# The update stage of a two-layer graph network: turns between GpSimd and VectorE, five replicated rows instead of eight, folds in four quarters of the array, blocks overlapped

## The chip, the cores and the metric

The kernel runs on one core of one Trainium2 chip. The metric is the device time of one execution in microseconds (us), from runs of the same program on the chip. Names of the engines: PE is TensorE (PEld its weight loads), DVE is VectorE, ACT is ScalarE, POOL is GpSimd, SP is SyncE, which here only issues DMAs. All data are fp32.

## The reference, cut to what matters

Two message-passing layers run over 6250 nodes (160 features: 64 scalars and 32 vectors of 3) and 206250 edges. The change touches only the last stage, the update of the second layer, which is a full tensor product of each node's features `x` with its aggregated messages `a`, plus a linear map and the residual:

```python
a0, a1 = _split(agg)                # 64 scalars, 32 vectors of 3
x0, x1 = _split(node_features)
out0 = (einsum('eu,ev,uvw->ew', x0, a0, wu000)
        + INV_SQRT3 * einsum('euk,evk,uvw->ew', x1, a1, wu110)) / sqrt(fan0)
out1 = (einsum('eu,evk,uvw->ewk', x0, a1, wu011)
        + einsum('euk,ev,uvw->ewk', x1, a0, wu101)) / sqrt(fan1)
ud0, ud1 = _lin(x0, x1, lu0, lu1)
return node_features + _merge(out0 + ud0, out1 + ud1)
```

## The kernel before, in words

`build` (L1847) runs nine stages one after the other: node normalisation, a first pass over the edges in windows, a second layer's normalisation, a pass over the edges by source, the transposed sums (`sums_transposed`) and last `update_nodes` (L1398). A stage starts when the one before has cleared its semaphores. Only `update_nodes` is changed.

`update_nodes` holds nodes along the free dimension. The 6272 padded nodes are 14 blocks of `B` = 448 nodes. The loop index `i` counts 7 pairs of blocks, `hb` the block in the pair, and each block takes `QS` = 8 steps `q` of four vector channels each; `s` is the running step (112 in all), and `k` its parity, by which the working tiles alternate. A step does this:

- **SP** (L1469 to L1486) loads `REP`, a ring of 4 slots. A slot holds 8 rows of 448 per partition: two of X0, three of X1, three of A1, each of the four channels' rows repeated over 32 partitions. A slot is filled again when steps `s-3` of DVE and POOL are over. Ahead of each block's first step, behind a wait for the step counter `used`, five DMAs load the block's own tiles `ND`, `NV`, `A0`, `A1`. Ahead of everything the same queue loads all weights (L1443 to L1452).
- **DVE** (L1527) forms `Z0` = X0 rows times `A0`, 1792 elements per partition from two SBUF operands; then (L1533) `ZC`, twice 1344 elements, each a PSUM bank (`pC`, `pB`) times three rows of `REP`.
- **POOL** (L1505) forms `Z1` = X1 rows times `A1`, 1344 elements from two SBUF operands. It waits for the slot and for `used`, not for DVE.
- **PE** runs `inner` for the next step (L1584, L1585: two 64-row matmuls that fill `pC` and `pB`), then `outer`: seven 64-column matmuls into `pU0` (L1599), which alternate between the two halves of the array's columns by `j = 7q + m`, and six 32-column folds of `ZC` into quarters 0, 1 and 2 of `pU1` (L1602). They all wait for `z_ready` (ZC) and `z1_ready` (Z1). At `q` = 7 the linear maps follow (L1605: 64 by 64; L1608: three of 32 by 32), the engine waits for its own last matmul (L1612), and ACT (L1560, L1561) copies `pU0` and `pU1` out; the next block's first `outer` waits for that copy (`u_ready`).
- In steps 1 to 7 of a pair, `turn` (L1624, L1625) transposes one tile of 128 nodes of the pair before into `pO`, of which there are two, and DVE's `output` (L1546) adds the residual, after the step's ZC. ACT stores seven tiles with one DMA (L1567).

Two lines say how the halves alternate and where the folds go:

```python
half = slice(S * (j % 2), S * (j % 2) + S)
last = nc.tensor.matmul(pU1[V * c:V * c + V, :], fold[:, :], ZC[:, k, m, c, :], ...
```

Of the kernel before, what the change touches and what calls it, by code (L numbers as in the profile page):

```python
# [11 lines left out]
P = 128  # L12
# [16 lines left out]
RING = 4  # L29
# [1368 lines left out]
def update_nodes(nc, io, scratch, RES, out):  # L1398
# [5 lines left out]
    with ExitStack() as ctx:  # L1404
# [5 lines left out]
        l0, l1 = sb("u_l0", [S, S]), sb("u_l1", [96, V])  # L1410
        fold = sb("u_fold", [P, V])
        both = sb("u_both", [P, S])
        ident = sb("u_ident", [96, 96])
        ND = sb("u_nd", [P, 2, B])
        NV = sb("u_nv", [96, 2, B])
        A0 = sb("u_a0", [P, 2, 2, B])
        A1 = sb("u_a1", [P, 2, 3, B])
        REP = sb("u_rep", [P, RING, 8, B])
# [4 lines left out]
        U1 = sb("u_u1", [96, 2, B])  # L1423
# [9 lines left out]
        bc_done, z_ready, z1_ready, used = sem("u_bc"), sem("u_z"), sem("u_z1"), sem("u_used")  # L1433
        u_done, u_ready, o_done, out_ready, out_out = sem("u_done"), sem("u_ready"), sem("u_o"), sem("u_out_ready"), sem("u_out")
# [7 lines left out]
        def _(sp):  # L1442
            sp.dma_start(w000[:, :, :].rearrange("p a b -> p (a b)"), io["wu000"]).then_inc(w_in, 16)  # L1443
            sp.dma_start(w110[:, :, :].rearrange("p a b -> p (a b)"), io["wu110"]).then_inc(w_in, 16)
            sp.dma_start(wbc[0:S, :, :].rearrange("p a b -> p (a b)"), io["wu011"]).then_inc(w_in, 16)
            sp.dma_start(wbc[S:P, :, :].rearrange("p a b -> p (a b)"), io["wu101"]).then_inc(w_in, 16)
            sp.dma_start(l0[:, :], io["lu0"]).then_inc(w_in, 16)
            for k in range(3):
                sp.dma_start(l1[V * k:V * k + V, :], io["lu1"]).then_inc(w_in, 16)  # L1449
            sp.dma_start(fold[:, :], io["fold"]).then_inc(w_in, 16)  # L1450
            sp.dma_start(both[:, :], io["both"]).then_inc(w_in, 16)
            sp.dma_start(ident[:, :], io["eye"]).then_inc(w_in, 16)  # L1452

# [15 lines left out]
            def body(i):  # L1469
                for hb in range(2):  # L1470
                    block = bass.ds(2 * i + hb, 1)

                    wait_from(sp, used, QS * (2 * i + hb - 1))
                    sp.dma_start(ND[0:S, hb, :], parts_in_rows("X0", block)).then_inc(nd_in[hb], 16)
                    sp.dma_start(ND[S:P, hb, :], parts_in_rows("A0", block)).then_inc(nd_in[hb], 16)
                    sp.dma_start(NV[:, hb, :], parts_in_rows("X1", block)).then_inc(nd_in[hb], 16)
                    sp.dma_start(flat(A0[:, hb, :, :]), quad("A0", block)).then_inc(nd_in[hb], 16)
                    sp.dma_start(flat(A1[:, hb, :, :]), quad("A1", block)).then_inc(nd_in[hb], 16)
# [9 lines left out]
            iterate(sp, NIT, body)  # L1488

        def rep_loaded(eng, i, hb, q):  # L1490
            n = QS * hb + q
            eng.wait_ge(rep_in[n % RING], 16 * 3 * (2 * QS // RING * i + n // RING + 1))

        @blk.gpsimd
        def _(pool):
            def body(i):
                for hb in range(2):
                    for q in range(QS):
                        s = 2 * QS * i + QS * hb + q
                        n = QS * hb + q  # L1500
                        if q == 0:
                            pool.wait_ge(nd_in[hb], 16 * 5 * (i + 1))
# [7 lines left out]
        def _(dve):  # L1510
# [4 lines left out]
            nc.vector.tensor_scalar(l1[:, :], l1[:, :], V ** -0.5, None, ALU.mult).then_inc(w_scaled, 1)  # L1515

            def body(i):
                for hb in range(2):
                    for q in range(QS):
# [3 lines left out]
                        if q == 0:  # L1523
                            dve.wait_ge(nd_in[hb], 16 * 5 * (i + 1))
                        rep_loaded(dve, i, hb, q)
                        wait_from(dve, used, s - 1)
                        nc.vector.tensor_tensor(  # L1527
                            Z0[:, k, :, :].rearrange("p (j v) n -> p j v n", j=2),
                            rep[:, 6:8, :].unsqueeze(2).to_broadcast([P, 2, 2, B]),
                            A0[:, hb, :, :].unsqueeze(1).to_broadcast([P, 2, 2, B]), ALU.mult)  # L1530
                        dve.wait_ge(bc_done, 2 * s + 2)  # L1531
                        for m, (bank, r) in enumerate(((pC[k], 0), (pB[k], 3))):
                            last = nc.vector.tensor_tensor(  # L1533
                                ZC[:, k, m, :, :], bank[:, :].unsqueeze(1).to_broadcast([P, 3, B]),
                                rep[:, r:r + 3, :], ALU.mult)
                        last.then_inc(z_ready, 1)
                        if 3 <= n < 3 + NSUB and not (isinstance(i, int) and i == 0):
                            output(i - 1, n - 3)

            def output(i, u):  # L1540
# [5 lines left out]
                nc.vector.tensor_tensor(OUT[:, u, :], pO[u % 2][:, :],  # L1546
# [417 lines left out]
```

## Time and profile before

| what | us |
|---|---|
| runs shown | 5972.2, 5981.98, 5982.05 (median 5981.98) |
| the profiled execution's own time | 5981.25 |
| its span (first to last instruction) | 5979.1 |
| update stage, from its first DMA issue to the end | 5174.06 to 5979.1 |

The span is 2.15 us shorter than the execution's own time; what is worked out from the trace is set against 5981.25.
### The profile page before, as it was taken

To read this page: it belongs to the slowest core of one execution; us is meant where nothing else is said; L and a number is where in the kernel's file an instruction comes from. 1 tells how busy PE (TensorE), PEld (TensorE's weight loads), DVE (VectorE), ACT (ScalarE), POOL (GpSimd) and SP (SyncE) were. 2 spreads that over 40 slices of the span, in tenths; PEclk is the share of its full clock that TensorE was granted. 3 is DMA by queue.
4 is the path that set the end of the run, shared out by engine and by line. 5 is a ranking of instruction groups with operands and counts; after the bars stand their busy time and mean duration, and the time that the engine had idled before them with its cause. 6 is when DMAs were issued, how large, how long until landed. Compare 5 with 4: busy or idle time off the path is not lost. (4 is left out here: it accounts for less than half of the span.)

```text
span 5979.1 us, 107336 instructions
## 1 busy us (share of the span) xinstructions
PE 4055.1 (68%) x30886; PEld 2473.2 (41%) x30886; DVE 3760.4 (63%) x10102; ACT 775.3 (13%) x2216; POOL 3597.1 (60%) x3384
## 2 busy tenths in 40 slices
PE   7388877777788776974444445544445377698998
PEld 4144444444444444743333344433334377432322
DVE  6367777677767765545555555555555433389998
ACT  1011111111111112421111111111111100000000
POOL 0377777777777773017777777777777600164443
PEclk9999999999999997557778777778777799899999
DMA  4356555655555555345555565555555499898986
GB/s 169 108 178 189 179 179 179 190 180 179 187 183 181 182 186 158 123 144 181 181 179 179 181 182 179 176 178 181 180 178 179 154 424 422 319 313 298 302 295 232
DMA packets 517439, 1220.13 MB, mean 204 GB/s; under 512 B 111576, under 2 KB 299946, under 8 KB 491548
## 3 DMA queue, kind: packets, MB, share of 16 engines
q1 hardware_dynamic: 296164, 895.13, 43.9%
q0 software_dynamic: 158672, 282.68, 16.2%
q10 hardware_dynamic: 62514, 41.13, 2.3%
q8 instruction: 56, 0.92, 0.1%
q14 instruction: 33, 0.27, 0.0%
HBM read 841.85 MB, written 376.76 MB: 204 GB/s over the span
## 5 line engine op out<-in xcount | busy, mean ns | idle before, releaser
L1091 POOL DMA_INDIRECT m_table<-e_ms,e_rows x1616 | 1609.9, 996 | 511.8 <-issue 449.4
L523 POOL DMA_INDIRECT e_g<-h_table,e_src x1616 | 1580.0, 978 | 497.6 <-issue 476.1
L99 DVE TENSOR_TENSOR e_pr<-e_pW,e_g 128x128 f32<-128x128 f32 (+1 forms) x4848 | 1042.8, 292 | 592.6 <-DMA e_g<-h_table,e_src 464.5
L1137 PE MATMUL e_pR<-e_bin,e_rest 128*128 128x200 bf16 x808 | 241.9, 299 | 1066.3 <-DVE e_hit L1182 1064.5
L602 PE MATMUL e_pW<-e_fc,e_hid 128*128 128x448 f32 x1616 | 754.0, 594 | 0.0
L1147 PE MATMUL e_pM<-e_yw,e_oh 128*128 128x160 f32 x3232 | 675.6, 364 | 11.9 <-DVE e_oh L1189 11.9
L1505 POOL TENSOR_TENSOR u_z<-u_rep,u_a 128x1344 f32<-128x1344 f32 x112 | 380.8, 3400 | 400.3 <-PE u_pU L1602 283.6
L1137 PEld LDWEIGHTS e_pR<-e_bin,e_rest 128*128 128x128 bf16 x808 | 83.5, 103 | 1240.9 <-DVE e_hit L1182 1238.3
L1147 PEld LDWEIGHTS e_pM<-e_yw,e_oh 128*128 128x128 f32 x3232 | 584.1, 237 | 14.8 <-issue 12.2
L615 PE MATMUL e_pS<-e_pr,e_st 128*32 128x160 f32 x12928 | 538.1, 306 | 14.4 <-DVE e_pr L99 13.9
L615 PEld LDWEIGHTS e_pS<-e_pr,e_st 128*32 128x32 f32 x12928 | 379.5, 111 | 335.3 <-issue 239.1
L1113 ACT ACTIVATE e_ms<-e_pM 128x640 f32<-128x640 f32 x404 | 284.6, 704 | 1789.1 <-DMA m_table<-e_ms,e_rows 1395.2
L593 PE MATMUL e_pH<-e_es,e_fc 128*128 128x512 f32 x404 | 261.2, 733 | 366.0 <-DMA e_es<-in_es 362.4
L1189 DVE SCALAR_TENSOR_TENSOR e_oh<-e_rel,e_node,e_attr 128x512 f32<-128x512 f32 x404 | 301.1, 745 | 271.5 <-issue 259.2
L602 PEld LDWEIGHTS e_pW<-e_fc,e_hid 128*128 128x128 f32 x1616 | 326.9, 209 | 296.0 <-issue 281.3
L1599 PE MATMUL u_pU<-u_z,u_w 128*64 128x448 f32 x1568 | 368.1, 556 | 56.6 <-DVE u_zc L1533 54.3
L1205 DVE TENSOR_SCALAR e_rows<-e_place,e_spare 128x4 int32<-128x4 f32 x404 | 101.6, 251 | 465.8 <-DMA m_table<-e_ms,e_rows 444.9
L1527 DVE TENSOR_TENSOR u_z<-u_rep,u_a 128x1792 f32<-128x1792 f32 x112 | 366.8, 3275 | 39.8 <-DMA u_rep<-a_table 18.4
L1303 PE MATMUL n_pS<-n_mb,n_oh 128*64 128x160 f32 x3724 | 280.8, 311 | 116.3 <-DVE n_oh L1284 116.3
L1182 DVE TENSOR_TENSOR e_hit<-e_pR,e_bin 128x200 f32<-128x200 f32 x808 | 290.1, 359 | 46.2 <-PE e_pR L1131 42.1
L1303 PEld LDWEIGHTS n_pS<-n_mb,n_oh 128*64 128x64 f32 x3724 | 263.5, 142 | 132.1 <-DVE n_oh L1284 87.8
L1284 DVE TENSOR_TENSOR n_oh<-n_mb,n_lanes 128x1216 f32<-128x1216 f32 x98 | 139.7, 1426 | 264.5 <-DMA n_mb<-m_table 264.5
(182 smaller groups left out, 5157.0 us busy)
## 6 DMA issues: line engine op xcount, KB each, us to landing
m_table<-e_zero SPq DMA_DIRECT2D x100, 1529.5 KB
n_mb<-m_table SPq DMA_DIRECT2D x98, 1529.5 KB
e_rel<-rel_row SPq DMA_DIRECT2D x202, 512.0 KB
e_attr<-in_attr_row SPq DMA_DIRECT2D x202, 500.0 KB
u_rep<-x_table SPq DMA_DIRECT2D x112, 672.0 KB
u_rep<-a_table SPq DMA_DIRECT2D x112, 672.0 KB
e_es<-in_es SPq DMA_DIRECT2D x202, 256.0 KB
u_rep<-x_table SPq DMA_DIRECT2D x112, 448.0 KB
```

Of the source, the lines that this page charges most:

```text
L99: mult = lambda o, a, b: nc.vector.tensor_tensor(o, a, b, ALU.mult)
L523: nc.gpsimd.indirect_dma_start(G[:, 2 * k + g, t, :], None, scratch["H0"], bass.IndirectOffsetOnAxis(ap=src[:, k, tile:tile + 1], axis=0)) ...
L602: nc.tensor.matmul(pW[pair][:, :], hid[:, k, P * pair:P * pair + P], fc2[:, :], start=True, stop=True).then_inc(w_done, 1)
L615: last = nc.tensor.matmul(pS[g][WIN * c:WIN * c + WIN, :], ST[:, k, GT * g + t, c, :], taken(pr, c), start=(t == 0), stop=False, skip_grou ...
L1091: nc.gpsimd.indirect_dma_start(scratch["M"], bass.IndirectOffsetOnAxis(ap=rows[:, j, t:t + 1], axis=0), MS[:, j, t, :], None).then_inc(sen ...
L1137: nc.tensor.matmul(both_tiles, rest[:, :], pair(g, half), start=False, stop=True, skip_group_check=True)
L1147: last = nc.tensor.matmul(pM[g][:, t // 2, D * (t % 2):D * (t % 2) + D], OH[:, g, P * t:P * t + P], YW[:, k, g, :], start=True, stop=True)
L1189: nc.vector.scalar_tensor_tensor(OH[:, g, :], rel[:, k, g, :], node[:, :], attr[:, k, g, :], ALU.is_equal, ALU.mult).then_inc(oh_ready, 1)
L1303: last = nc.tensor.matmul(pS[n % 2][HALF * b:HALF * b + HALF, :], OH[:, n % 2, b, q, :], MB[:, n % SLOTS, b, q, 0:D], start=(q == 0), stop ...
L1505: nc.gpsimd.tensor_tensor(Z1[:, n % 2, :, :], REP[:, n % RING, 0:3, :], A1[:, hb, :, :], ALU.mult).then_inc(z1_ready, 1)
L1527: nc.vector.tensor_tensor(Z0[:, k, :, :].rearrange("p (j v) n -> p j v n", j=2), rep[:, 6:8, :].unsqueeze(2).to_broadcast([P, 2, 2, B]), A ...
L1599: nc.tensor.matmul(pU0[half, :], w, z, start=(j < 2), stop=(j >= 7 * QS - 2), skip_group_check=True)
```

## The change

- **Turns.** DVE signals `z0_ready` after Z0; POOL waits for it before Z1; DVE's next Z0 waits for `z1_ready`.
- **Five rows.** `REP` loses its three A1 rows. The weights `wu011` are laid out the other way round, so that the second ZC multiplies `pB` with the block's own `A1`, which is already in SBUF, and each step has a fold matrix of its own for it.
- **Order on PE.** The halves alternate by `m % 2`; the seven 64-column matmuls are split by waits, four behind `z0_ready`, three behind `z1_ready`, then the folds behind `z_ready`. The folds go to quarters 2, 3, 0, 1, 2, 3, so that the last 64-column matmul (columns 0 to 63) is followed by folds in columns 64 to 127. The linear maps use quarters 2, 3, 1.
- **Blocks overlapped.** `pU0` is doubled, `pO` is single. The `inner` of the next pair's first step is issued before the last `outer` of a pair; the engine no longer waits for its own last matmul. ACT copies `pU1` first. The block tiles are loaded (six DMAs) at `q` = 3 of the block before.
- **Weights.** Their 11 DMAs are issued from ACT's queue instead of SP's.
- **Output.** DVE's `output` stands between Z0 and ZC; `turn` of tile `u` waits for the output of tile `u-1`.

The diff, cut to its core:

```diff
-        REP = sb("u_rep", [P, RING, 8, B])
+        REP = sb("u_rep", [P, RING, 5, B])
...
-        pU0, pU1 = pb("u_pU0", [P, B]), pb("u_pU1", [96, B])
+        pU0, pU1 = [pb(f"u_pU0{k}", [P, B]) for k in range(2)], pb("u_pU1", [P, B])
...
-        pO = [pb(f"u_pO{k}", [P, D]) for k in range(2)]
+        pO = pb("u_pO", [P, D])
...
         def _(sp):
-            sp.dma_start(w000[:, :, :].rearrange("p a b -> p (a b)"), io["wu000"]).then_inc(w_in, 16)
...
                         wait_from(sp, z_ready, s - 3)
                         wait_from(sp, z1_ready, s - 3)
-                        sp.dma_start(flat(REP[:, slot, 6:8, :]), repeat("X0", q, block)).then_inc(rep_in[slot], 16)
+                        sp.dma_start(flat(REP[:, slot, 3:5, :]), repeat("X0", q, block)).then_inc(rep_in[slot], 16)
                         sp.dma_start(flat(REP[:, slot, 0:3, :]), repeat("X1", q, block)).then_inc(rep_in[slot], 16)
-                        sp.dma_start(flat(REP[:, slot, 3:6, :]), repeat("A1", q, block)).then_inc(rep_in[slot], 16)
+                        if q == 3 and (hb == 0 or more):
+                            nodes(i + hb, 1 - hb)
...
                         wait_from(pool, used, s - 1)
+                        pool.wait_ge(z0_ready, s + 1)
                         nc.gpsimd.tensor_tensor(Z1[:, n % 2, :, :], REP[:, n % RING, 0:3, :], A1[:, hb, :, :], ALU.mult).then_inc(z1_ready, 1)
...
                         wait_from(dve, used, s - 1)
+                        wait_from(dve, z1_ready, s)
                         nc.vector.tensor_tensor(
                             Z0[:, k, :, :].rearrange("p (j v) n -> p j v n", j=2),
...
+                            A0[:, hb, :, :].unsqueeze(1).to_broadcast([P, 2, 2, B]), ALU.mult).then_inc(z0_ready, 1)
                         if 3 <= n < 3 + NSUB and not (isinstance(i, int) and i == 0):
                             output(i - 1, n - 3)
+                        dve.wait_ge(bc_done, 2 * s + 2)
+                        for m, (bank, by) in enumerate(((pC[k], rep[:, 0:3, :]), (pB[k], A1[:, hb, :, :]))):
...
+                def summed(m):
+                    half = slice(S * (m % 2), S * (m % 2) + S)
...
+                def folded(m, c, place, first):
+                    r = slice(V * place, V * place + V)
+                    return nc.tensor.matmul(pU1[r, :], fold[:, q if m else QS, :], ZC[:, k, m, c, :],
...
+                pe.wait_ge(z0_ready, s + 1)
...
+                for m in range(4):
+                    summed(m)
+                pe.wait_ge(z1_ready, s + 1)
+                for m in range(4, 7):
+                    summed(m)
                 pe.wait_ge(z_ready, s + 1)
...
+                folded(0, 0, 2, True)
+                folded(0, 1, 3, True)
+                folded(0, 2, 0, True)
+                folded(1, 2, 1, True)
+                folded(1, 0, 2, False)
+                last = folded(1, 1, 3, False)
...
-                        last.then_inc(u_done, 1)
-                        pe.wait_ge(u_done, 2 * i + hb + 1)
-                    pe.sem_inc(used, 1)
...
-                wait_from(pe, out_ready, before(i, u))
+                wait_from(pe, out_ready, i * NSUB + u)
...
                     if n + 1 < len(steps):
                         inner(i, *steps[n + 1])
+                    elif more:
+                        inner(i + 1, *steps[0])
                     outer(i, hb, q)
```

How the order of instructions moves is shown at three places.

PE at the end of a pair of blocks, before: the last two steps, the linear maps, and the next pair's first two `inner` (`u_pC`, `u_pB`).

```order
L1584 MATMUL u_pC<-u_nd,u_wbc 128x448
L1585 MATMUL u_pB<-u_nd,u_wbc 128x448
L1599 MATMUL u_pU<-u_z,u_w 64x448 x7
L1602 MATMUL u_pU<-u_zc,u_fold 32x448 x6
L1599 MATMUL u_pU<-u_z,u_w 64x448 x7
L1602 MATMUL u_pU<-u_zc,u_fold 32x448 x6
L1605 MATMUL u_pU<-u_nd,u_l 64x448
L1608 MATMUL u_pU<-u_nv,u_l 32x448 x3
L1584 MATMUL u_pC<-u_nd,u_wbc 128x448
L1585 MATMUL u_pB<-u_nd,u_wbc 128x448
L1584 MATMUL u_pC<-u_nd,u_wbc 128x448
L1585 MATMUL u_pB<-u_nd,u_wbc 128x448
```

PE at the same place in the changed kernel (L1595, L1596 are `inner`, L1606 the 64-column matmuls, L1610 the folds):

```order
L1595 MATMUL u_pC<-u_nd,u_wbc 128x448
L1596 MATMUL u_pB<-u_nd,u_wbc 128x448
L1606 MATMUL u_pU<-u_z,u_w 64x448 x7
L1610 MATMUL u_pU<-u_zc,u_fold 32x448 x6
L1595 MATMUL u_pC<-u_nd,u_wbc 128x448
L1596 MATMUL u_pB<-u_nd,u_wbc 128x448
L1606 MATMUL u_pU<-u_z,u_w 64x448 x7
L1610 MATMUL u_pU<-u_zc,u_fold 32x448 x6
L1631 MATMUL u_pU<-u_nd,u_l 64x448
L1634 MATMUL u_pU<-u_nv,u_l 32x448 x3
L1595 MATMUL u_pC<-u_nd,u_wbc 128x448
L1596 MATMUL u_pB<-u_nd,u_wbc 128x448
```

One `inner` has moved ahead of the last `outer`; the numbers and shapes of the matmuls are the same.

DVE in a step with an `output`, before and then changed (L1527 and L1529 are Z0, L1533 and L1537 ZC, L1546 and L1547 the output):

```order
L1527 TENSOR_TENSOR u_z<-u_rep,u_a 128x1792
L1533 TENSOR_TENSOR u_zc<-u_pC,u_rep 128x1344
L1533 TENSOR_TENSOR u_zc<-u_pB,u_rep 128x1344
L1546 TENSOR_TENSOR u_out<-u_pO,residual_kept 128x160
L1527 TENSOR_TENSOR u_z<-u_rep,u_a 128x1792
```

```order
L1529 TENSOR_TENSOR u_z<-u_rep,u_a 128x1792
L1547 TENSOR_TENSOR u_out<-u_pO,residual_kept 128x160
L1537 TENSOR_TENSOR u_zc<-u_pC,u_rep 128x1344
L1537 TENSOR_TENSOR u_zc<-u_pB,u_a 128x1344
L1529 TENSOR_TENSOR u_z<-u_rep,u_a 128x1792
```

The output has moved from behind ZC to between Z0 and ZC, and the second ZC reads `u_a` instead of `u_rep`.

SP's queue at the start of the changed stage; before, the 11 weight DMAs and five block DMAs stood ahead of the first `u_rep`:

```order
L1463 DMA u_nd<-x_table 64x1x448
L1464 DMA u_nd<-a_table 64x1x448
L1465 DMA u_a<-a_table 128x1x896
L1466 DMA u_a<-a_table 128x1x1344
L1467 DMA u_nv<-x_table 64x1x448
L1468 DMA u_nv<-x_table 32x448
L1478 DMA u_rep<-x_table 128x1x896
L1479 DMA u_rep<-x_table 128x1x1344
```

The weight DMAs have left the queue for ACT's, the block's `u_nv` is two DMAs, and a step's `u_rep` is two DMAs instead of three.

## Rows read from the trace of the kernel before

**Rows 1.** Stretches: length, busy (count) of PE PEld DVE ACT POOL, clock, DMA, GB/s
```profile
5181.00:5200.00 19.00, 3.35 (x8) 1.27 (x8) 2.35 (x5) 0.00 (x0) 0.00 (x0) 0.50 0.91 293
5529.20:5639.10 109.90, 100.39 (x524) 32.50 (x524) 102.95 (x56) 1.94 (x4) 50.41 (x16) 1.00 0.90 301
```

**Rows 2.** Timeline of DVE, POOL and PE around two steps of the fifth pair
```profile
5601.61 4.03 DVE L1527 TENSOR_TENSOR u_z<-u_rep,u_a 128x1792 f32<-128x1792 f32 x1
5605.56 1.54 DVE L1533 TENSOR_TENSOR u_zc<-u_pC,u_rep 128x1344 f32<-128x1344 f32 x1
5608.49 3.12 DVE L1527 TENSOR_TENSOR u_z<-u_rep,u_a 128x1792 f32<-128x1792 f32 x1
...
5600.73 3.04 POOL L1505 TENSOR_TENSOR u_z<-u_rep,u_a 128x1344 f32<-128x1344 f32 x1 [3.85 <-PE u_pU L1602]
...
5601.74 3.22 PE L1599 MATMUL u_pU<-u_z,u_w 128*64 128x448 f32 x14 [0.17 <-DVE u_zc L1533]
```

**Rows 3.** Timeline of DVE and POOL in the first pair of blocks
```profile
5218.83 2.03 DVE L1527 TENSOR_TENSOR u_z<-u_rep,u_a 128x1792 f32<-128x1792 f32 x1 [0.77 <-PE u_pU L1602]
...
5218.87 4.90 POOL L1505 TENSOR_TENSOR u_z<-u_rep,u_a 128x1344 f32<-128x1344 f32 x1 [0.83 <-PE u_pU L1602]
```

**Rows 4.** Chain that ended last, first pair: start, duration, what
```profile
5284.80 3.15 PE u_pU L1599 x14
5287.95 1.63 PE u_pU L1602 x12
...
5290.54 3.15 PE u_pU L1599 x14
```

**Rows 5.** Timeline of PE and PEld in the second step (odd q)
```profile
5215.78 0.92 PE L1599 MATMUL u_pU<-u_z,u_w 128*64 128x448 f32 x3
...
5216.53 0.54 PE L1599 MATMUL u_pU<-u_z,u_w 128*64 128x448 f32 x1
5217.00 0.15 PEld L1602 LDWEIGHTS u_pU<-u_zc,u_fold 128*32 128x32 f32 x6 [0.70 <-issue]
```

**Rows 6.** Timeline of PE: linear maps and the next pair; a turn and what follows
```profile
5300.04 0.96 PE L1605 MATMUL u_pU<-u_nd,u_l 64*64 64x448 f32 x2
...
5302.23 0.61 PE L1584 MATMUL u_pC<-u_nd,u_wbc 64*128 64x448 f32 x1 [0.35 <-PE u_pU L1608]
...
5539.77 0.43 PE L1624 MATMUL u_pO<-u_both,u_u 128*128 128x64 f32 x2
...
5540.38 0.64 PE L1584 MATMUL u_pC<-u_nd,u_wbc 64*128 64x448 f32 x1
```

**Rows 7.** Start of the stage: timeline of SP's queue
```profile
5174.06 0.35 SPq L1443 DMA_DIRECT2D u_w<-in_wu  x1
...
5180.37 0.65 SPq L1474 DMA_DIRECT2D u_nd<-x_table  x1
```

**Rows 8.** Start of the stage: chain that ended last
```profile
5185.66 14.75 DMA u_rep<-a_table
...
5200.50 2.03 DVE u_z L1527
...
5205.56 5.78 PE u_pU L1599 x14
```

**Rows 9.** End of the stage, chain
```profile
5964.54 0.91 PE u_pU L1608 x6
...
5968.96 0.34 DVE u_out L1546
...
5969.34 0.69 PE u_pO L1624 x2
5970.03 0.48 PE u_pO L1625 x2
...
5973.96 0.33 DVE u_out L1546
```

**Rows 10.** DMA issues of the stage: tiles, queue, count, KB each
```profile
u_rep<-a_table SPq DMA_DIRECT2D x112, 672.0 KB
```

More of the change, by code:

```diff
@@ L1442, in _ @@
         def _(sp):
-            sp.dma_start(w000[:, :, :].rearrange("p a b -> p (a b)"), io["wu000"]).then_inc(w_in, 16)
[L1444 to L1452, printed above, removed]
             def repeat(name, q, block):
@@ L1590, in outer @@
                 k = (QS * hb + q) % 2
+                def summed(m):
+                    half = slice(S * (m % 2), S * (m % 2) + S)
+                    w, z = (w000[:, 4 * q + m, :], Z0[:, k, m, :]) if m < 4 else (w110[:, q, :], Z1[:, k, m - 4, :])
+                    nc.tensor.matmul(pU0[hb][half, :], w, z, start=(q == 0 and m < 2), stop=(q == QS - 1 and m == 5), skip_group_check=True)
+                def folded(m, c, place, first):
+                    r = slice(V * place, V * place + V)
+                    return nc.tensor.matmul(pU1[r, :], fold[:, q if m else QS, :], ZC[:, k, m, c, :],
+                                            start=(q == 0 and first), stop=(q == QS - 1 and place == 0), skip_group_check=True)
@@ L1591, in outer @@
+                pe.wait_ge(z0_ready, s + 1)
+                if q == 0:
+                    wait_from(pe, u0_ready, 2 * i + hb - 1)
+                for m in range(4):
[3 more added lines that the diff above has]
+                    summed(m)
                 pe.wait_ge(z_ready, s + 1)
-                pe.wait_ge(z1_ready, s + 1)
                 if q == 0:
-                    wait_from(pe, u_ready, 2 * i + hb)
-                for m in range(7):
-                    j = 7 * q + m
-                    half = slice(S * (j % 2), S * (j % 2) + S)
-                    w, z = (w000[:, 4 * q + m, :], Z0[:, k, m, :]) if m < 4 else (w110[:, q, :], Z1[:, k, m - 4, :])
-                    nc.tensor.matmul(pU0[half, :], w, z, start=(j < 2), stop=(j >= 7 * QS - 2), skip_group_check=True)
@@ L1600, in outer @@
-                for m in range(2):
-                    for c in range(3):
-                        last = nc.tensor.matmul(pU1[V * c:V * c + V, :], fold[:, :], ZC[:, k, m, c, :],
-                                                start=(q == 0 and m == 0), stop=False, skip_group_check=True)
+                    wait_from(pe, u1_ready, 2 * i + hb)
+                folded(0, 0, 2, True)
+                folded(0, 1, 3, True)
+                folded(0, 2, 0, True)
+                folded(1, 2, 1, True)
@@ L1604, in outer @@
+                folded(1, 0, 2, False)
+                last = folded(1, 1, 3, False)
                 if q == QS - 1:
-                    nc.tensor.matmul(pU0[0:S, :], l0[:, :], ND[0:S, hb, :], start=False, stop=True, skip_group_check=True)
-                    for c in range(3):
+                    nc.tensor.matmul(pU0[hb][0:S, :], l0[:, :], ND[0:S, hb, :], start=False, stop=True, skip_group_check=True)
+                    for c in quarter:
                         r = slice(V * c, V * c + V)
@@ L1626, in turn, with body @@
+                nc.tensor.matmul(pO[:, S:D], flat1[:, tile_cols(u)], ident[:, :], start=True,
                                  stop=True).then_inc(o_done, 1)
-            def body(i):
-                steps = [(hb, q) for hb in range(2) for q in range(QS)]
-                inner(i, *steps[0])
+            steps = [(hb, q) for hb in range(2) for q in range(QS)]
+            def body(i, more=True):
                 for n, (hb, q) in enumerate(steps):
@@ L1637, in body @@
                         turn(i - 1, n - 1)
-            iterate(pe, NIT, body, 2)
+            inner(0, *steps[0])
+            for i in range(2):
+                body(i)
+            with pe.Fori(2, NIT - 1) as i:
+                body(i)
+            body(NIT - 1, False)
             for u in range(NSUB):
```

98 lines of the change are left out of this document (55 added, 43 removed).

## The prediction

> **What bounds the kernel now.** I read the stretches of the stage first, then the timeline of its three working engines, then the chain of waits.
>
> The stretch of one whole pair of blocks [rows 1] lasts 109.9 us; PE is busy for 100.4 of it, DVE for 103.0, POOL for 50.4, at a full clock (1.00) and with the DMA engines at 0.90. Two engines are almost full, so the question is which of them waits for the other, and on what.
>
> The timeline tells it [rows 2]. ZC takes 1.54 us. Z0 takes 4.03 us at 5601.61 and 3.12 at 5608.49, but 2.03 in the first pair [rows 3]. The reason is POOL's Z1: it started at 5600.73 and took 3.04, to 5603.77, and Z0 ended at 5605.64, 1.87 later. Z0 did nothing until Z1 was over. In the first pair it is the other way round: Z0 starts 0.04 before Z1, takes its 2.03, and Z1 takes 4.90, which is 2.03 less the 0.04, plus 2.91. So the two instructions with two SBUF operands exclude each other, and whichever starts first makes the other wait. ZC, with one operand in PSUM, excludes nothing: those last 2.91 us of Z1 ran beside the ZC that follows Z0. When POOL is the loser, nobody notices: the step then lasts 5.74 us from one `outer` to the next [rows 4] and PE has no gap in it. When DVE loses, ZC is late and PE waits for it: from 5601.61 to 5608.49, Z0 to Z0, a step takes 6.88 [rows 2]. Over the pair the mean is (109.9 - 3.7 - 4.3) / 16 = 6.4, the linear maps and turns priced below taken off.
>
> The PE step of 5.74 us is 3.15 for seven 64-column matmuls, 1.63 for six folds and 0.96 for `inner` [rows 4]. The first of these is four slots of 0.75 (two matmuls share a slot, the seventh is alone in its own) and about 0.15; the folds are two slots and 0.13. **PE's step is the floor under everything that the turns can give back.**
>
> **Does the new order shorten PE's step?** It puts folds for columns 64 to 127 behind a 64-column matmul in columns 0 to 63, so that they could run beside it. The trace of before holds this very case, mirrored. In a step of odd `q` the seventh matmul lies in columns 64 to 127, and the next fold goes to quarter 0. In [rows 5] the last two matmul instructions of the low half start by 5215.78 and are over some 0.37 later; the seventh's second instruction starts at 5216.53 and lasts a slot half, to 5216.9. Quarter 0 has then been free for about 0.75 us, yet its weights are loaded at 5217.00, after the seventh is through, and the loader idles 0.70 ahead of it. So a 32-column matmul did not start beside a 64-column one. I take the step as unchanged at 5.74: the new order has four slots of 64 columns and two of 32, as before. The Trainium skill, page "TensorEngine Tiling (Array Packing)", section "Tiling Modes" (its key properties), says the same: "Changing tiling mode (not just tile) drains the TensorE". By that rule this part is worth nothing.
>
> **The turns.** After the change DVE and POOL alternate by semaphore. Their loop is Z0 2.03, Z1 3.04 and two handovers. No row shows a handover between these two; the nearest are DVE to PE, 0.04 (output ends 5969.30, PE starts 5969.34 [rows 9]), and the 0.17 of [rows 2]. I take 0.1: 2.03 + 3.04 + 0.2 = 5.27. DVE's own work in a step is 2.03, 2.93 for two ZC (5605.56 to 5608.49 [rows 2]) and at most 0.34 for an output [rows 9], 5.3 in all. Both are under 5.74, so PE has no cause to wait, and the 6.4 us steps become 5.74. What is late next is nothing but PE.
>
> **Sum for PE**, from the first `outer` to the last linear map. Before: 5205.56 [rows 8] to 5965.45 [rows 9], 759.9 us. After: 112 outers of 3.15 + 1.63 = 535.4; 110 `inner` behind the first outer at 0.96 = 105.6; 14 sets of linear maps at 1.84 (5300.04 to 5302.23 less the 0.35 of idling [rows 6]) = 25.8; 42 turns at 0.61 (5539.77 to 5540.38 [rows 6]) = 25.6; the first outer's 64-column matmuls at half clock, 5.78 instead of 3.15 [rows 8], 2.6. Together 695.0, so **64.9 us less**. This holds the overlap of blocks too: the waits at a block's end are simply absent from the sum, since `inner` runs ahead and the copy of `pU0` has a bank of its own. The copy of `pU1` is hidden behind the next step's `inner` and 64-column matmuls, 4.1 us.
>
> **Waits added on PE.** Each outer gets two more semaphore waits. Where Z0 and Z1 are long done I cost them at nothing; if each stopped the array as the wait in [rows 2] did, 0.17, they would take 112 x 2 x 0.17 = 38 us back. I take nothing, since in the first pair two waits per outer (for ZC and Z1, already met) leave steps of 5.74 without a gap [rows 4]. 38 is the bound above.
>
> **DMA.** A step loses 672 KB of 1792 [rows 10]. At 0.90 busy the DMA engines did not set the pace of the pair, so this pays only at the start. The six block DMAs stand behind the fourth step's rows in SP's queue and are needed four steps later, some 23 us; hidden.
>
> **Start.** The first Z0 begins at 5200.50, when the third row DMA lands [rows 8]. Lower bound of the gain: 672 KB less at 293 GB/s [rows 1], 2.3 us. Upper bound: that and the 6.3 us in which SP issued weights before the first block DMA (5174.06 to 5180.37 [rows 7]), 8.6. The weights share the engines from ACT's queue and DVE needs them all, so I take 5, the middle. A loss I leave out: even 2 MB of weights at half of 293 GB/s take 14 us from 5174, and are in well before 5200. Further, the first outer no longer waits for ZC: it starts 0.1 after Z0's end, not at 5205.56, 3.0 earlier. Start: **8 us less** (5 to 12).
>
> **End.** With one `pO`, the last turns go in single file: 1.17 for both transposes, 0.34 for the output and 0.04 twice, 1.6 us [rows 9], six times after the first output, 9.5 us; before, from the first output's end to the last's, 5969.30 to 5974.29, 5.0. **4.5 us more** (3 to 5).
>
> 64.9 + 8 - 4.5 = 68.4. The profiled execution took 5981.25, so the forecast is **5913 us**; the median of the runs, 5981.98, is 0.7 higher, which changes nothing.
>
> **Rivals.**
>
> *The tiles do run side by side.* Against it: [rows 5]. For it: that was a fold in the low half beside a high one, and the new order is the mirror image. Then the seventh matmul shares a slot with two folds, the four last folds share one, a slot of 0.75 and a switch of 0.14 go, and the step is 4.85. PE's sum falls by 112 x 0.89 to 595; the loop of DVE and POOL, 112 x 5.27 = 590, is then as long, and the two together come to some 600. 95 less than the forecast: **5818**. Chance 13%. The Trainium skill, page "TensorE: Matmul & The Clock Gate", section "Part 3: Packing small matmuls — row/col tiling", stands on this side: "Each 32×32 tile of the array can hold a different weight set and compute on a different output slice", with no word of a drain. Rows 5 speak against reading it so across widths.
>
> *The added waits are paid*, 38 us as above: **5951**. Chance 8%.
>
> *Slower: Z1 beside ZC.* The turns put Z1 wholly beside ZC in every step. If that pair excluded each other as well, a step would be 2.03 + 2.93 + 3.04 and handovers, 8.1 us, 112 of them 907 against 759.9: **about 6125**. It decides from a Z1 of 4.7 us on: 112 steps of 2.03 + 4.7 + 0.2 are as long as the stage now, with start and end. Against it: in [rows 3] Z1 ran its last 2.91 us beside two ZC and was not stretched by them. Chance 3%.
>
> *The turns change nothing*, because PE loses as much elsewhere: I see no row for it; 1%.
>
> **How the numbers follow.** The forecast has 75%. Its own range: start 12 and end 3 give 5907, and the runs shown reach 10 below their median, so 5898 at the low end; the 38 us of waits with a start of 5 and an end of 5 give 5954, rounded to 5955. That leaves out the side-by-side case and the slower one, 16%. A measurement of this kernel can tell about 0.2%, 12 us. Faster by more: forecast, side by side, waits, together 95%; within: 2%; slower: 3%.
>
> **What would show it.** In the changed profile: Z0 at a mean of 2.0 us, not 3.3, and POOL's Z1 at 3.0 without a stretched one; 3.15 us from the first 64-column matmul of a step to its first fold; pairs of blocks of 99.8 us (16 x 5.74 + 2 x 1.84 + 7 x 0.61) and PE without gaps; the chain almost all PE. A fold loaded while the seventh matmul runs, and pairs near 86 us, would make the prediction wrong on one side; gaps of PE ahead of the fifth or the first matmul of a step, or Z1 above 3.1, on the other.

## The result and the profile after

| | median, us | runs, us |
|---|---|---|
| before | 5982.01 | 5972.2 to 5986.49 (4) |
| changed | 5895.33 | 5874.6 to 5913.78 (4) |

The ratio is 0.9856, 95% interval 0.9821 to 0.9891: the changed kernel is faster by 86.7 us. The profiled execution took 5895.09, its span is 5893.3. The forecast was 5913 with a low end of 5898; the median lies 17.7 under the one and 2.7 under the other.

The traces show two different things in this. The update stage, from its first DMA issue (5154.63) to the end, takes 738.7 us instead of 805.0, 66.4 less; 68.4 was forecast. The other 19.4 us of the spans' difference of 85.8 lie ahead of it, in code that the change doesn't touch.

**The update stage.** Its stretches, as in [rows 1]:

```profile
5154.00:5181.00 27.00, 1.25 (x4) 0.84 (x6) 2.95 (x7) 0.00 (x0) 0.00 (x0) 0.50 0.94 292
5529.20:5628.70 99.50, 99.50 (x525) 32.09 (x525) 80.95 (x55) 1.96 (x4) 48.91 (x16) 1.00 0.71 221
```

A pair of blocks lasts 99.5 us (forecast 99.8) and PE is busy for all of it; DVE has fallen from 103.0 to 81.0. The DMA engines, 0.90 busy before, have room. From Z0 to Z0 sixteen steps later the pairs take 91.6, 98.7 and four times 99.5; before, 96.6, then 109.4 to 111.3. Timeline of all engines in two steps, to be held against [rows 2] (the 1.70 of the folds and the 3.22 are ends as modelled; the starts count):

```profile
5503.54 3.22 PE L1606 MATMUL u_pU<-u_z,u_w 128*64 128x448 f32 x14
5503.86 2.02 DVE L1529 TENSOR_TENSOR u_z<-u_rep,u_a 128x1792 f32<-128x1792 f32 x1
...
5505.97 3.06 POOL L1505 TENSOR_TENSOR u_z<-u_rep,u_a 128x1344 f32<-128x1344 f32 x1 [2.14 <-DVE u_z L1529]
5506.04 1.55 DVE L1537 TENSOR_TENSOR u_zc<-u_pC,u_rep 128x1344 f32<-128x1344 f32 x1
5506.69 0.16 PEld L1610 LDWEIGHTS u_pU<-u_zc,u_fold 128*32 128x32 f32 x8 [0.70 <-issue]
5506.69 1.70 PE L1610 MATMUL u_pU<-u_zc,u_fold 128*32 128x448 f32 x12
...
5507.50 1.55 DVE L1537 TENSOR_TENSOR u_zc<-u_pB,u_a 128x1344 f32<-128x1344 f32 x1
...
5508.31 0.43 PE L1644 MATMUL u_pO<-u_both,u_u 128*128 128x64 f32 x2
...
5508.93 0.64 PE L1595 MATMUL u_pC<-u_nd,u_wbc 64*128 64x448 f32 x1
...
5509.06 2.02 DVE L1529 TENSOR_TENSOR u_z<-u_rep,u_a 128x1792 f32<-128x1792 f32 x1
...
5509.88 3.22 PE L1606 MATMUL u_pU<-u_z,u_w 128*64 128x448 f32 x14
```

Z0 takes 2.02, then POOL starts Z1 and DVE its two ZC beside it, and neither is stretched. The first fold starts 3.15 us after the first 64-column matmul, exactly as before [rows 4]: no fold began beside the seventh. This step has a turn (5508.31 to 5508.93, 0.62), hence 6.34 from 5503.54 to 5509.88; without one it is 5.73. The groups of the stage say the same over all 112 steps (columns: busy us, mean ns; idle before, releaser). First PE's 64-column matmuls before:

```profile
L1599 PE MATMUL u_pU<-u_z,u_w 128*64 128x448 f32 x1568 | 368.1, 556 | 56.6 <-DVE u_zc L1533 54.3 <-ACT u_u L1561 1.2
```

and in the changed kernel these, the folds, Z1 and Z0:

```profile
L1606 PE MATMUL u_pU<-u_z,u_w 128*64 128x448 f32 x1568 | 360.9, 546 | 1.3 <-POOL u_z L1505 1.3
L1610 PE MATMUL u_pU<-u_zc,u_fold 128*32 128x448 f32 x1344 | 190.1, 547 | 0.0
L1505 POOL TENSOR_TENSOR u_z<-u_rep,u_a 128x1344 f32<-128x1344 f32 x112 | 342.4, 3057 | 372.4 <-DVE u_z L1529 372.4
L1529 DVE TENSOR_TENSOR u_z<-u_rep,u_a 128x1792 f32<-128x1792 f32 x112 | 226.9, 2025 | 123.3 <-PE u_pU L1610 48.2 <-PE u_pU L1634 34.6 <-DMA u_rep<-x_table 33.5
```

Before, PE waited 54.3 us in all for ZC; now it waits once for Z1, 1.3 us in the first step, and never for ZC. DVE waits for PE, not the other way round.

**Ahead of the stage.** In `middle_nodes`, the node stage between the two passes over the edges, the windows read (length; busy and count of PE, PEld, DVE, ACT, POOL; granted clock; DMA share; GB/s), first before:

```profile
2395.00:2425.00 30.00, 30.00 (x103) 23.22 (x103) 14.50 (x45) 11.79 (x50) 0.00 (x0) 0.50 0.33 112
2425.00:2455.00 30.00, 26.17 (x91) 19.91 (x90) 14.81 (x55) 13.62 (x57) 0.00 (x0) 0.50 0.28 90
```

and in the changed kernel:

```profile
2391.00:2421.00 30.00, 25.26 (x139) 19.36 (x138) 20.65 (x70) 19.01 (x77) 0.00 (x0) 0.84 0.56 193
2421.00:2451.00 30.00, 26.18 (x109) 20.00 (x108) 20.26 (x68) 16.78 (x66) 0.00 (x0) 0.67 0.47 157
2451.00:2481.00 30.00, 30.00 (x107) 23.78 (x107) 14.52 (x45) 13.13 (x56) 0.00 (x0) 0.50 0.37 127
```

The instructions are the same. Before, the granted clock stays at the lower level, 1.2 GHz (0.50 in every window of the stage); in this execution it rose to the higher, 2.4 GHz, for some 30 of the 60 us from 2391 to 2451, as the 0.84 and 0.67 work out. Why it rose in the one and not in the other is not shown. The stage, from the table load ahead of its first copy (L806) to its last copy (L996), took 276.8 us instead of 296.5: 19.7, which is the rest of the difference.

### The profile page after: what moved, and what is told of

Same layout as the page of the kernel before. It is cut to its first block and busy times, and to the rows that moved or that the text cites. A ratio compares the mean times of both kernels' runs of the same rounds, so it can differ in the third digit from the quotient of the medians.

```text
span 5893.3 us, 107135 instructions
## 1 busy us (share of the span) xinstructions
PE 4031.9 (68%) x30886; PEld 2466.3 (42%) x30886; DVE 3626.1 (62%) x10103; ACT 775.4 (13%) x2216; POOL 3560.2 (60%) x3384
## 5 line engine op out<-in xcount | busy, mean ns | idle before, releaser
L1147 PEld LDWEIGHTS e_pM<-e_yw,e_oh 128*128 128x128 f32 x3232 | 594.3, 241 | 13.7 <-issue 11.0
L1505 POOL TENSOR_TENSOR u_z<-u_rep,u_a 128x1344 f32<-128x1344 f32 x112 | 342.4, 3057 | 372.4 <-DVE u_z L1529 372.4
L1606 PE MATMUL u_pU<-u_z,u_w 128*64 128x448 f32 x1568 | 360.9, 546 | 1.3 <-POOL u_z L1505 1.3
L1529 DVE TENSOR_TENSOR u_z<-u_rep,u_a 128x1792 f32<-128x1792 f32 x112 | 226.9, 2025 | 123.3 <-PE u_pU L1610 48.2
```

What stands on the lines that cost most here:

```text
L1147: last = nc.tensor.matmul(pM[g][:, t // 2, D * (t % 2):D * (t % 2) + D], OH[:, g, P * t:P * t + P], YW[:, k, g, :], start=True, stop=True)
L1606: nc.tensor.matmul(pU0[hb][half, :], w, z, start=(q == 0 and m < 2), stop=(q == QS - 1 and m == 5), skip_group_check=True)
```

## The experiments

Theory, after the result: the update stage gained what was forecast, by the turns and by PE's later waits; what came on top is the clock of `middle_nodes`, which differs from execution to execution whatever the kernel. Lengths by stage, from the profile of each run (update stage from its first DMA issue; pairs are Z0 to Z0, range over the second to the sixth):

```
run                        span    middle  update  first pair  later pairs   runs' median
before                     5979.1  296.5   805.0    96.6       109.4-111.3   5982.01
changed                    5893.3  276.8   738.7    91.6        98.7-99.5    5895.33
e1  changed again          5903.7  287.3   738.9    91.4        98.8-99.5    5909.25
e2  halves swapped         5914.3  297.0   739.3    91.6        98.9-99.5    5902.94
e3  no turns               5917.3  297.2   740.3    91.3        99.5-101.6   5900.67
e4  all 32 columns         5850.2  297.5   680.6    89.1        89.2-92.4    5848.48
e5  joint waits            5930.5  297.4   745.2    95.2        99.4-100.8   5914.90
e6  joint waits, no turns  5964.4  296.9   789.8    95.1       106.6-108.3   5951.08
e7  before, with turns     5925.6  296.6   766.4    96.6       103.0-105.6   5942.32
e8  eight rows             5876.0  241.1   756.1   101.8       100.1-100.9   5916.61
e9  changed, filler        5846.9  224.2   738.9    91.4        99.1-99.5    5841.65
e10 before, filler         5904.4  226.4   804.3    97.9       107.5-111.2   5903.18
e11 e4, loads spread       5764.4  242.6   647.6    86.5        85.4-85.8    5792.74
e12 e11 with filler        5745.5  224.3   648.5    86.5        85.4-85.8    5747.71
```

The update stage repeats within 0.9 us where its code is the same; the middle stage, unfilled, ranges over 56. Span less both is 4877.5 before, 4877.9 in the changed kernel, and 4862.6 to 4887.9 over all.

The lengths are those of one profiled execution each; the medians are of four to nineteen runs that spread by some 30 us and more (without filler), so they can't tell apart versions that differ by a few us. They also don't follow the lengths exactly. Against the runs of before beside them, e1 to e8 gained 3 to 26 us less by their medians than their update stages are shorter than 805.0; the first measurement gained 20 more, e11 2 more, the pair with filler (e9, e10) 4 less. The runs that were not profiled have no lengths by stage, so where this comes from is open.

**The changed kernel again (e1), unedited.**

> The changed kernel once more. Theory (the update stage gained 66 us, and the other 19 of the profiled difference lie in the unchanged middle stage, whose clock was half throughout before and partly full after): the update stage lasts 738 to 740 us again, whatever the total; the total follows the clock of the middle stage, 5875 to 5915. Rival (the change shortens the earlier stages too): the middle stage, first aggregate copy to the last Y copy, is again about 277 us and not 296.

Median 5909.25 (5876.72 to 5915.88), ratio 0.9898 (0.9843 to 0.9953) against runs of before with a median of 5961.98. The update stage came out at 738.9 again; the middle one at 287.3, between the two values of the first pair of traces. By the medians the same code, unedited, now gained 52.7 us, where the first measurement gave 86.7: the one lies as far under the forecast of 68.4 as the other above it.

**Fold order (e2).** The halves are swapped, so that the seventh matmul lies in columns 64 to 127 and the first fold in the same half.

```diff
-                    half = slice(S * (m % 2), S * (m % 2) + S)
+                    half = slice(S * ((m + 1) % 2), S * ((m + 1) % 2) + S)
```

> The seventh 64-column matmul moved into the half into which the next folds go, so that nothing can run side by side. Theory (a fold never starts beside a 64-column matmul): 3.15 us from the first 64-column matmul to the first fold, pairs of blocks of 99.1 us, stage 738.7, all as in the changed kernel within 1 us. Rival (they do run side by side and the trace hides it): 0.9 us more in each of 112 steps, a stage some 100 us longer.

Update stage 739.3, the first fold still 3.15 after the first matmul:

```profile
5551.67 3.22 PE L1606 MATMUL u_pU<-u_z,u_w 128*64 128x448 f32 x14
5554.82 1.70 PE L1610 MATMUL u_pU<-u_zc,u_fold 128*32 128x448 f32 x12
```

So the new fold order is worth nothing.

**All tiles 32 columns wide (e4).** Each 64-column matmul becomes two:

```diff
+                    for p in range(2):
+                        r = slice(S * (m % 2) + V * p, S * (m % 2) + V * p + V)
+                        nc.tensor.matmul(pU0[hb][r, :], w[:, V * p:V * p + V], z, start=(q == 0 and m < 2),
+                                         stop=(q == QS - 1 and m == 5), skip_group_check=True)
```

> Each 64-column matmul of the changed kernel split into two of 32 columns, so that all matmuls of an outer have one width; same arithmetic. Theory (only the change of width keeps folds from running beside the seventh matmul): five slots instead of six and one switch less, an outer of 3.9 us instead of 4.78; the loop of VectorE and GpSimd, 2.03 + 3.05 and two handovers of 0.1 to 0.15, 5.35, is then the bound, pairs of 86 to 88 us, a stage 75 to 90 us shorter. Rival (twice the instructions make issue or weight loads the bound, or the loop of the turns costs more than its parts): pairs of 95 us or more, no gain or a loss.

Median 5848.48, ratio 0.9785 (0.9727 to 0.9843). Timeline of Z0 and Z1, and of PE in one step (L1607 the summing matmuls, L1612 the folds):

```profile
5541.33 2.02 DVE L1529 TENSOR_TENSOR u_z<-u_rep,u_a 128x1792 f32<-128x1792 f32 x1 [0.23 <-POOL u_z L1505]
...
5543.43 3.06 POOL L1505 TENSOR_TENSOR u_z<-u_rep,u_a 128x1344 f32<-128x1344 f32 x1 [2.14 <-DVE u_z L1529]
...
5546.53 2.02 DVE L1529 TENSOR_TENSOR u_z<-u_rep,u_a 128x1792 f32<-128x1792 f32 x1 [0.24 <-POOL u_z L1505]
...
5546.55 1.32 PE L1607 MATMUL u_pU<-u_z,u_w 128*32 128x448 f32 x10
5547.34 0.55 PE L1612 MATMUL u_pU<-u_zc,u_fold 128*32 128x448 f32 x2
5547.70 0.54 PE L1607 MATMUL u_pU<-u_z,u_w 128*32 128x448 f32 x2
5547.72 1.30 PE L1612 MATMUL u_pU<-u_zc,u_fold 128*32 128x448 f32 x10
```

Here a fold starts at 5547.34 while the second instructions of the seventh matmul are still to come, at 5547.70: tiles of one width do run side by side, into different banks. With e2 and the unchanged 3.15 this bears out the rule that the prediction cited (the Trainium skill, "TensorEngine Tiling (Array Packing)", "Tiling Modes"): it is the change of width that keeps them apart. A step is now 5.20 us (Z0 at 5541.33 and 5546.53), and it is bound by the turns: 2.02 + 3.06 and 0.12 for both handovers, where I had taken 0.2. The stage is 58 us shorter than the changed kernel's, and not the expected 75 to 90: the pairs take longer than 16 such steps (83.2), since DVE waited 41.7 us in the stage for replicated rows (us in total, times, longest):

```profile
DVE u_z L1529 <- DMA u_rep<-x_table: 41.7, 14, 3.8
```

**The turns, and PE's waits (e3, e5, e6).** e3 takes out the two waits that make DVE and POOL alternate; e5 puts all three waits of PE ahead of the first matmul, as before the change; e6 does both.

```diff
-                        pool.wait_ge(z0_ready, s + 1)
-                        wait_from(dve, z1_ready, s)
```

```diff
                 pe.wait_ge(z0_ready, s + 1)
+                pe.wait_ge(z1_ready, s + 1)
+                pe.wait_ge(z_ready, s + 1)
...
-                pe.wait_ge(z1_ready, s + 1)
...
-                pe.wait_ge(z_ready, s + 1)
```

> The changed kernel without the two waits that make GpSimd and VectorE take turns. Theory (the turns are the main part of the gain): Z0 waits for Z1 again, its mean rises from 2.03 to about 3.3 us, pairs after the first take 104 to 108 us instead of 99.1, the stage is 30 to 60 us longer. Rival (the overlap of blocks made the gain, and the loss to the lock is hidden): pairs stay at 99 to 100 and the stage within 5 us.

> The changed kernel with its turns, but PE waits for Z0, Z1 and ZC together ahead of the first 64-column matmul, as before the change. After the run without turns kept pairs of 99 us, the theory is: either the turns or the split waits alone keep PE from waiting. Then pairs stay at 99.1 us and the stage at 739. Rival (the split waits alone made the gain): PE waits for ZC again, pairs of 104 us or more, a stage over 770.

> Both undone: no turns, and PE waits for all three products together. Theory (one of the two is needed): Z0 loses to Z1 with ZC and PE behind it, pairs after the first of 104 to 108 us, a stage of 770 to 800. Rival (the overlap of blocks, the place of the output or the fewer rows did it): pairs of 99 to 100, a stage under 745.

My belief that the turns carry the gain fell with e3: update stage 740.3, 1.6 more. Its Z0 was stretched (mean 3.10), and it did not matter:

```profile
5683.89 2.79 DVE L1527 TENSOR_TENSOR u_z<-u_rep,u_a 128x1792 f32<-128x1792 f32 x1
...
5681.76 3.05 POOL L1504 TENSOR_TENSOR u_z<-u_rep,u_a 128x1344 f32<-128x1344 f32 x1 [2.67 <-PE u_pU L1608]
...
5682.54 3.22 PE L1604 MATMUL u_pU<-u_z,u_w 128*64 128x448 f32 x14
...
5688.27 3.22 PE L1604 MATMUL u_pU<-u_z,u_w 128*64 128x448 f32 x14
```

Since PE needs only Z0 for its first matmuls, ZC may come late, and the step is still 5.73. Nor are the split waits needed where there are turns: e5 gives 745.2, 6.5 more. Without either, e6, the stage takes 789.8 (15.2 less than before; by the medians, ratio 0.9995, 0.9962 to 1.0027, no difference is clear), and the wait that [rows 2] show is back:

```profile
5678.84 4.89 DVE L1527 TENSOR_TENSOR u_z<-u_rep,u_a 128x1792 f32<-128x1792 f32 x1 [0.51 <-PE u_pU L1632]
...
5678.82 3.03 POOL L1504 TENSOR_TENSOR u_z<-u_rep,u_a 128x1344 f32<-128x1344 f32 x1 [5.53 <-PE u_pU L1632]
...
5687.04 3.19 PE L1604 MATMUL u_pU<-u_z,u_w 128*64 128x448 f32 x14 [1.03 <-DVE u_zc L1535]
```

So turns and split waits are two cures for one ill, worth 51.1 us together (789.8 - 738.7); the first to be put in takes 45 to 50 of it, the second 1.6 to 6.5.

**The turns alone on the kernel before (e7).** The same two waits and the signal behind Z0.

> The kernel before with the turns alone. Theory: no step waits for a Z0 that stands behind Z1; steps of 5.74, and what is left of the loss is the end of each block: pairs of 103 to 105 us, a stage of 765 to 775 instead of 805. Rival (turns do nothing by themselves): 109.9 and 805.

Update stage 766.4, 38.6 less than before; median ratio 0.9968 (0.9946 to 0.999), which is 6 to 32 us and so less than the trace says. By the traces the other 27.7 of the 66.4 need the rest of the change. No run takes the overlap of blocks, the place of the output or the weights' queue by itself, so how the 27.7 divide is open; the next run prices the rows in the changed kernel.

**Eight rows in the changed kernel (e8).** The three A1 rows are loaded as before, and not used.

```diff
+                        sp.dma_start(flat(REP[:, slot, 5:8, :]), repeat("A1", q, block)).then_inc(rep_in[slot], 16)
```

> The changed kernel with the three A1 rows loaded into the ring again, where nothing reads them; same arithmetic. Theory (the transfers never set the pace of a pair): pairs of 99.1 to 99.5 us, the first Z0 2 to 4 us later, a stage of 740 to 745. Rival (the DMA engines at 0.90 were a bound that the trace puts down to others): pairs of 104 us or more and waits of VectorE for the rows, a stage of 775 or more.

Both theories missed: 756.1, 17.5 more. Z0 first starts 28.0 after the first DMA issue instead of 26.0; the first pair takes 101.8 instead of 91.6; each later one only 0.8 to 1.4 more. The group of Z0 in the stage has 70.2 us of waiting for rows, where the changed kernel has 33.5:

```profile
L1530 DVE TENSOR_TENSOR u_z<-u_rep,u_a 128x1792 f32<-128x1792 f32 x112 | 226.8, 2025 | 141.3 <-DMA u_rep<-a_table 70.2 <-PE u_pU L1611 31.3 <-PE u_pU L1635 29.7
```

So the five rows are worth some 17 us here, mostly in the first pair; I had counted them at the start alone. With eight rows and the shorter steps the DMA engines are 0.91 busy over the first pair and 0.96 in a later one (5460 to 5560), 0.71 with five.

**A filler for the clock (e9, e10).** In `middle_nodes` alone, ahead of each turn of PE, matmuls that the turn overwrites:

```diff
+                wait_from(pe, at_ready, n)
+                for _ in range((12, 2, 1)[min(u, 2)]):
+                    nc.tensor.matmul(pT[:, 0, :], ident[:, :], ident[:, :], start=True, stop=True)
                 pe.wait_ge(copied, n + 1)
                 pe.wait_ge(combined, n + 1)
-                wait_from(pe, at_ready, n)
```

> The changed kernel with filler matmuls in the middle stage alone (the second layer's normalisation between the two passes over the edges): 128x128 matmuls into the bank that the transposes overwrite, 12 ahead of the first tile of a block, 2 ahead of the second, 1 ahead of each other, so that TensorE doesn't idle there. The update stage is untouched. Theory (the run-to-run spread, and all of the profiled difference beyond 66 us, is the clock of the middle stage): its granted clock is near 1.00 for most of it instead of 0.50, it takes at most 245 us instead of 277 to 297, the update stage stays at 738 to 740, the span falls to 5865 or less and the runs lie within 15 us of each other. Rival (the spread comes from elsewhere): the middle stage is short or long as it may be, and the runs still lie 30 us or more apart. If the filler doesn't raise the clock, it adds about 9 us of TensorE a block at half clock, some 60 us, and the middle stage takes 340 to 360.

> The kernel before with the same filler in the middle stage. Theory: middle stage as in the changed kernel with filler, to 5 us; update stage 803 to 807; the difference between the two filled kernels is the update stage's alone, 64 to 69 us by spans and by medians. Rival (part of the gain lies in other stages): the two differ by 80 us or more, as the first measurement of the change had it (86.9).

One window of that stage in the changed kernel with filler:

```profile
2421.00:2451.00 30.00, 28.22 (x194) 23.73 (x192) 23.86 (x81) 21.60 (x89) 0.00 (x0) 1.00 0.56 192
```

The clock is at its higher level there, and the stage takes 224.2 and 226.4 us in the two kernels. The runs now lie within 11 us of each other for the changed kernel (5837.79 to 5848.75) and 15 for the one before (seven runs, 5898.56 to 5913.63), against 41 for the changed kernel's eight runs without filler (5874.6 to 5915.88) and 57 for the ten runs of before measured beside these, on the same chip (5921.27 to 5978.31). Most of the spread was that stage's clock. The two filled kernels differ by 65.4 in the update stage and by 61.5 in the medians; by spans 57.5. The last two are below the 64 to 69 that I expected: the stages outside of both took 10.2 us more in e9 than in e10. What makes those vary by this much stays open.

**A better version (e11, e12).** e4 with the six block loads spread over four steps; then that with the filler.

```diff
-                        if q == 3 and (hb == 0 or more):
-                            nodes(i + hb, 1 - hb)
+                        if 3 <= q <= 6 and (hb == 0 or more):
+                            nodes(i + hb, 1 - hb, ((0, 1), (2,), (3,), (4, 5))[q - 3])
```

> All matmuls of the outer step 32 columns wide (each 64-column matmul as two 32-column ones, as in the run before with that edit), and the six block loads spread over four steps (two, one, one, two) instead of all behind the fourth step's rows. Theory (the pairs of 92 us there are 86 to 87 and 37 us of waits of VectorE on replicated rows, because 1.5 MB of block loads go ahead of the rows in SyncE's queue): the waits on the rows fall under 10 us, the pairs to 87 to 89, the update stage from 680.6 to 650 to 660. Rival (the DMA engines have no room left at a step of 5.2 us, so that the wait only moves to other steps): waits of 30 us and more remain, pairs of 91 to 93, update stage 675 to 685.

> Both edits together: 32-column matmuls with spread block loads in the update stage, filler matmuls in the middle stage. If the two stages don't touch each other, the changed kernel with filler alone (5841.65) less what the update stage gave up between the two traces (738.9 - 647.6 = 91.3) gives 5750; middle stage 222 to 228, update stage 646 to 650, runs within 16 us of each other. Rival (the filler only helped by chance of the run, or costs the following stages): 5770 or more, or runs over 30 us apart.

Waits of DVE in e11's update stage (us in total, times, longest):

```profile
DVE u_z L1531 <- POOL u_z L1507: 21.1, 69, 0.8
...
DVE u_z L1531 <- DMA u_rep<-x_table: 0.4, 1, 0.4
```

The 41.7 us of waits for rows in e4 are 0.4: the loads had stood in SP's queue ahead of the rows of the next steps, and behind one such set, whose last load was issued at 5382.37 in e4, the DMA engines were 0.99 busy from 5380 to 5400, though 0.71 over 5300 to 5850. The pairs fell to 85.4, more than expected, the stage to 647.6; median 5792.74, ratio 0.9738 (0.9693 to 0.9783). e12 has a median of 5747.71 (5742.66 to 5756.85), where 5750 came out of the sum, ratio 0.9629 (0.9595 to 0.9663): it is 219 us below the runs of before beside it, and 148 and 162 below the changed kernel's medians of 5895 and 5909.

## Why the prediction came out as it did

**PE's step, the floor: right.** 5.73 against 5.74, no gain from the fold order (e2), pairs of 99.5 against 99.8. From the first `outer` (5182.98) to the last linear map (5875.09) it is 692.1 us against 695.0: the first seven matmuls took 4.63 (5182.98 to 5187.61) and not the 5.78 of [rows 8], and 0.01 a step makes another 1.1; the last 0.6 is not traced. The 5.78 were priced at half clock; here the granted clock was 1.00 from 5183 on (before, 0.50 until 5210), and the 4.63 hold the one wait for Z1:

```profile
5185.96 1.34 PE L1606 MATMUL u_pU<-u_z,u_w 128*64 128x448 f32 x5 [1.26 <-POOL u_z L1505]
```

**The turns: the stall was the right one, the cure was not one alone.** Z0 is 2.02 in every step and Z1 3.06, as worked out, and the loop is shorter than PE's step, as worked out. But the split waits by themselves do almost the same (e3). I had costed these only as a loss, up to 38 us, and not seen that they take PE off ZC's path.

**Added waits on PE: nothing, right.** 1.3 us in the whole stage, all in its first step.

**DMA: too low.** "This pays only at the start" holds for the later pairs to about 1 us each, not for the first pair (e8).

**Start: 3.2 instead of 8.** Of the 3.0 for the first `outer` not waiting for ZC 2.7 came. The 5 for fewer bytes ahead did not. The weights before, in the timeline, from the first instruction of DVE that needs them:

```profile
5184.30 1.56 DVE L1513 TENSOR_SCALAR u_w<-u_w 128x2048 f32<-128x2048 f32 x2 [29.29 <-DMA u_ident<-in_eye]
```

and the start of the changed stage:

```profile
5158.84 5.30 SPq L1478 DMA_DIRECT2D u_rep<-x_table  x1
...
5177.03 1.56 DVE L1513 TENSOR_SCALAR u_w<-u_w 128x2048 f32<-128x2048 f32 x2 [41.52 <-DMA u_l<-in_lu]
...
5180.66 2.03 DVE L1529 TENSOR_TENSOR u_z<-u_rep,u_a 128x1792 f32<-128x1792 f32 x1 [0.96 <-DMA u_rep<-x_table]
...
5182.98 1.73 PE L1606 MATMUL u_pU<-u_z,u_w 128*64 128x448 f32 x8
```

Z0 began 26.0 us after the stage's first issue, before 26.4 [rows 7, 8]. The DMA engines were as full as before (292 GB/s against 293), now with weights and rows of four steps at once: the weights landed only at 5177, 22.4 after the start where it had been 10.2, and the first rows just behind them. My "well before" for the weights was wrong, because I gave them half the bandwidth and no competitor but the first rows. The Trainium skill, page "DMA: Bandwidth & Descriptors", section "Issuing engines are not separate DMA queues", says that the SP and ACT queues are served by the same DMA engines; the rows above agree (22.4 against 10.2 at 292 GB/s). That the move to ACT's queue made the delay is not shown by a run of its own. But e8, with all else changed and eight rows, starts Z0 28.0 after the first issue: so the three rows were worth 2.0 there, near the prediction's lower bound of 2.3, and the rest of the change lost 1.6 (28.0 against 26.4).

**End: right.** The last six turns in single file; two of their outputs in the timeline:

```profile
5880.09 0.33 DVE L1547 TENSOR_TENSOR u_out<-u_pO,residual_kept 128x160 f32<-128x160 f32 x1 [1.13 <-PE u_pO L1645]
...
5881.68 0.33 DVE L1547 TENSOR_TENSOR u_out<-u_pO,residual_kept 128x160 f32<-128x160 f32 x1 [1.26 <-PE u_pO L1645]
```

1.59 apart, forecast 1.6; from the last linear map to the end it is 18.2 us against 13.7, the 4.5 of the sum [rows 9].

Together 67.8 + 3.2 - 4.5 = 66.4 (each rounded) against 68.4. PE's 2.9 more and the start's 4.8 less partly cancel, so that the sum came this near is in part luck.

**The low end of the range: the step that failed.** "The runs shown reach 10 below their median, so 5898" took the spread of three runs for the spread of the kernel, and all stages outside the change for constant. The middle stage alone has 241 to 297.5 us, of one code, in the profiles without filler; the profiled run of before has its long state (296.5 at 5981.25), the three runs shown lie at 5972 to 5982 like it, and later runs of the same kernel reach down to 5910. With a long middle stage the changed kernel measures about what was forecast: e2, whose update stage equals the changed kernel's within 0.6, had 297.0 there and took 5916.09. The changed kernel's own longest runs, 5913.78, 5912.97 and 5915.88, fit that, but were not profiled. So the profiled run's distance of 17.9 from the forecast (5895.09 against 5913) is 2.0 missing in the update stage and 19.4 gained outside it, which no term of the sum had. The rows that would have said so were in the trace of before: PE 26 to 30 of 30 us busy at 0.50, a stage bound by PE at the lower level of its clock. A low end some 55 us lower, the 56 by which this stage ranged, would have been the honest one.

**The rivals.** Side by side: not across widths, as [rows 5] had it; with one width (e4, e11) the step fell to 5.20, bound by the turns as that rival had it. Waits paid: no, 1.3 us. Z1 stretched by ZC: no, 3.06.

## What to carry to other kernels

Where one engine waits for another that is held up by a third, look whether the waiting engine needs all that it waits for: here splitting its wait gave as much as taking the contention away (49.5 and 44.6 us), and both together hardly more. Spread large loads over the steps of a queue rather than putting them behind one another: the rows behind them were late here, though the DMA engines had room over the stage as a whole. Before giving a range, look for stages that a PE at its lower clock bounds: their time can change between executions without any change of code, and a change measured against few runs takes that in.

## What the runs showed that was not expected

- `middle_nodes` can stay at a granted clock of 0.50 throughout (296.5 us before, with PE 26 to 30 of 30 us busy from 2391 to 2601), or rise for a part of it (241.1 in e8); filling PE's pauses, of which the longest comes once a block (3.47 us for ACT's L810 at 2448.99 of the changed kernel), brought it to 1.00 for 120 us (2391 to 2511 in e9) and the stage to 224 us, although the filler is additional work.
- 32-column folds into one bank run beside 32-column matmuls into another (5547.34 beside 5547.70 in e4), beside 64-column ones they don't (3.15 in the changed kernel and in e2): two narrow matmuls in place of a wide one made the step shorter, 5.20 instead of 5.73, not longer.
- A handover by semaphore between DVE and POOL costs almost nothing: in e4 Z1 starts 5543.43, 0.08 after Z0's end (5541.33 + 2.02), and the next Z0 at 5546.53, 0.04 after Z1's.
